# Attention values at half the bytes through DRAM, late weights loaded group by group, and a layer norm shared between GpSimd and VectorE

## The diff under test

The value rows in DRAM shrink from 2 x 128 to 128 floats (the zeros between the heads are no longer stored), and a window's read takes 64 floats a row in place of 128. VectorE's clearing of the rows' buffer goes, ScalarE writes a block's values in one operation, and GpSimd places a tile's windows by two copies of 64 partitions. The loads of the three weight arrays move from before group 2 to after groups 2, 3 and 4, one each. GpSimd waits for the end of more of its own operations. In the experts' stage GpSimd normalises blocks 2, 3 and 4 and adds the gate's bias; VectorE normalises the other five, and routes block 0 ahead of the low parts from block 2 on.

```diff
-        v_rows, v_windows = m.sb("v_rows", [P, 2, TB, 2, E]), m.sb("v_windows", [P, 2, WINDOWS, E])
+        v_rows, v_windows = m.sb("v_rows", [P, 2, TB, E]), m.sb("v_windows", [P, 2, WINDOWS, E // 2])
...
-                    rows = bass.AP(v_dram.tensor, first * 2 * E + e * E, [[2 * E, KWIN], [SUBQ * 2 * E, WINDOWS], [1, E]])
+                    rows = bass.AP(v_dram.tensor, first * E + e * (E // 2), [[E, KWIN], [SUBQ * E, WINDOWS], [1, E // 2]])
...
-            for r, (first, shared) in zip(raw, (("Wg", "Sg"), ("Wu", "Su"), ("Wd", "Sd"))):
-                sp.dma_start(r[:, NPAIR:NU, :], drams[shared]).then_inc(late_loaded, 16)
-                sp.dma_start(r[:, 0:NPAIR, :], drams[first]).then_inc(late_loaded, 16)
             for n in range(2, GROUPS):
                 place(n)
                 place_windows(n)
+                if n < 5:
+                    r, first, shared = raw[n - 2], ("Wg", "Wu", "Wd")[n - 2], ("Sg", "Su", "Sd")[n - 2]
+                    sp.dma_start(r[:, NPAIR:NU, :], drams[shared]).then_inc(late_loaded, 16)
+                    sp.dma_start(r[:, 0:NPAIR, :], drams[first]).then_inc(late_loaded, 16)
...
-                heads = v_windows[:, n % 2, buf * NSUB:(buf + 1) * NSUB, :].rearrange("p j (g r w) -> p (j g) r w", g=NG, r=2)
-                pool.tensor_copy(slots[:, :, 0:3:2, :], heads).then_inc(v_done, 1)
+                for e in range(2):
+                    rows = slice(e * KWIN, (e + 1) * KWIN)
+                    slots = vw[rows, buf * NSUB * NG:(buf + 1) * NSUB * NG, :].rearrange("p s (r w) -> p s r w", w=16)
+                    heads = v_windows[rows, n % 2, buf * NSUB:(buf + 1) * NSUB, :].rearrange("p j (g r d) -> p (j g) r d", g=NG, r=2)
+                    pool.tensor_copy(slots[:, :, 0:3:2, e * D:(e + 1) * D], heads).then_inc(v_done, 1)
+                    pool.wait_ge(v_done, ONE + tile * 2 + e + 1)
...
-                for e in range(2):
-                    places = v_rows[:, k % 2, :, e, :].rearrange("p t (h w) -> p t h w", w=2 * D)[:, :, :, e * D:(e + 1) * D]
-                    heads = bank.rearrange("p (t e h d) -> p t e h d", t=TB, e=2, d=D)[:, :, e, :, :]
-                    last = act.activation(places, heads, ACT.Copy, scale=1 / ASCALE)
-                last.then_inc(v_taken, 1)
+                act.activation(v_rows[:, k % 2, :, :].rearrange("p t e -> p (t e)"), bank, ACT.Copy, scale=1 / ASCALE).then_inc(v_taken, 1)
...
-            dve.memset(v_rows[:, :, :, :, :], 0.0).then_inc(a_done, 1)
...
+    ON_POOL = (2, 3, 4)
...
+            def normalise(k):
+                pool.wait_ge(xn_ready, ONE + k)
+                pool.wait_ge(turned_ready, ONE + k - 1)
+                for j in range(TB):
+                    t = k * TB + j
+                    last = pool.tensor_scalar(xn[:, k % 2, j, :], x[:, t, :], mv[:, t, 0:1], rstd[:, t:t + 1], ALU.subtract, ALU.mult)
+                last.then_inc(xn_ready, 1)
...
+            for k in ON_POOL:
+                normalise(k)
+                choose(k - 2)
+            for k in range(ON_POOL[-1] - 1, NBLK):
+                choose(k)
...
-                if k == 3:
+                if k == ON_POOL[-1]:
                     turn_weights(0)
...
-            for k in range(NBLK):
+            low_turned(0)
+            low_turned(1)
+            for piece in range(PIECES):
+                route(0, piece)
+            for k in range(2, NBLK):
                 low_turned(k)
-                if k < NBLK - 2:
-                    normalise(k + 2)
-                if k > 0:
-                    choose(k - 1)
-                if k == 1:
-                    for piece in range(PIECES):
-                        route(0, piece)
-            choose(NBLK - 1)
+                if k + len(ON_POOL) < NBLK:
+                    normalise(k + len(ON_POOL))
```

More of the change, by code:

```diff
@@ L257, in place_windows @@
                 if n > 1:
-                    sp.wait_ge(v_done, ONE + (n - 1) * GT)
+                    sp.wait_ge(v_done, ONE + (n - 1) * GT * 2)
                 for e in range(2):
-                    rows = bass.AP(v_dram.tensor, first * 2 * E + e * E, [[2 * E, KWIN], [SUBQ * 2 * E, WINDOWS], [1, E]])
+                    rows = bass.AP(v_dram.tensor, first * E + e * (E // 2), [[E, KWIN], [SUBQ * E, WINDOWS], [1, E // 2]])
                     sp.dma_start(v_windows[e * KWIN:(e + 1) * KWIN, n % 2, :, :], rows).then_inc(v_placed, 16)
             def clear_rows(first, rows):
-                zeros = drams["zero_f32"][0:rows * 2 * E].rearrange("(r e) -> r e", e=2 * E)
+                zeros = drams["zero_f32"][0:rows * E].rearrange("(r e) -> r e", e=E)
                 sp.dma_start(v_dram[first:first + rows, :], zeros).then_inc(out_loaded, 16)
@@ L309, in place_values @@
                     pool.wait_ge(att_ready, ONE + tile - GT + 1)
-                slots = vw[:, buf * NSUB * NG:(buf + 1) * NSUB * NG, :].rearrange("p s (r w) -> p s r w", w=16)
-                heads = v_windows[:, n % 2, buf * NSUB:(buf + 1) * NSUB, :].rearrange("p j (g r w) -> p (j g) r w", g=NG, r=2)
-                pool.tensor_copy(slots[:, :, 0:3:2, :], heads).then_inc(v_done, 1)
+                for e in range(2):
[4 more added lines that the diff above has]
+                    pool.wait_ge(v_done, ONE + tile * 2 + e + 1)
             def add_out(k):
@@ L317, in add_out @@
                 pool.tensor_tensor(xt, xt, c["a_out"][:, :][:, None, :].broadcast_to([P, TB, E]), ALU.add).then_inc(bias_added, 1)
+                pool.wait_ge(bias_added, ONE + k + 1)
             clear(0)
@@ L322, in _ @@
             clear(2)
+            pool.wait_ge(cleared, ONE + 6)
             for tile in range(B * NQT):
@@ L325, in _ @@
                 if tile == 0:
-                    pool.wait_ge(a_done, ONE + 3)
+                    pool.wait_ge(a_done, ONE + 2)
                 if tile < EARLY:
@@ L336, in _ @@
                     pool.tensor_scalar(src[:, units, :], src[:, units, :], scale, None, ALU.mult).then_inc(scaled, 1)
+                    pool.wait_ge(scaled, ONE + i + 1)
                 i = tile - LOW_AT
@@ L341, in _ @@
                     pool.tensor_tensor(parts[:, units, 1, :], src[:, units, :], parts[:, units, 0, :], ALU.subtract).then_inc(split_low, 1)
+                    pool.wait_ge(split_low, ONE + i + 1)
         @block.tensor
@@ L411, in attend @@
                 last.then_inc(den_ready, 1)
-                pe.wait_ge(v_done, ONE + tile + 1)
+                pe.wait_ge(v_done, ONE + (tile + 1) * 2)
                 for pp in range(2):
@@ L464, in _ @@
             turn_x(1)
-            pe.wait_ge(a_done, ONE + 2)
+            pe.wait_ge(a_done, ONE + 1)
             project(LEFT, QCOLS, bank_q, 0)
@@ L477, in _ @@
             pe.wait_ge(v_taken, ONE + EARLY)
-            pe.wait_ge(a_done, ONE + 3)
+            pe.wait_ge(a_done, ONE + 2)
             pe.wait_ge(const_loaded, ONE + 4 * 16)
@@ L508, in take_values @@
                 act.wait_ge(v_ready, ONE + k + 1)
-                if k < 2:
-                    act.wait_ge(a_done, ONE + 1)
-                for e in range(2):
-                    places = v_rows[:, k % 2, :, e, :].rearrange("p t (h w) -> p t h w", w=2 * D)[:, :, :, e * D:(e + 1) * D]
-                    heads = bank.rearrange("p (t e h d) -> p t e h d", t=TB, e=2, d=D)[:, :, e, :, :]
-                    last = act.activation(places, heads, ACT.Copy, scale=1 / ASCALE)
-                last.then_inc(v_taken, 1)
+                act.activation(v_rows[:, k % 2, :, :].rearrange("p t e -> p (t e)"), bank, ACT.Copy, scale=1 / ASCALE).then_inc(v_taken, 1)
                 if k > 0:
@@ L519, in take_values @@
                 rows = v_dram[LEFT + k * BLK:LEFT + (k + 1) * BLK, :].rearrange("(t p) e -> p t e", p=P)
-                act.dma_start(rows, v_rows[:, k % 2, :, :, :].rearrange("p t e w -> p t (e w)")).then_inc(v_written, 16)
+                act.dma_start(rows, v_rows[:, k % 2, :, :]).then_inc(v_written, 16)
             def split(piece):
@@ L1242, in feed_forward @@
         logits = up
-        chain, chosen = m.sem("chain", "dve"), m.sem("chosen", "dve")
+        chain, chosen = m.sem("chain", "dve"), m.sem("chosen", "pool")
         var_ready, std_ready = m.sem("var_ready", "dve"), m.sem("std_ready", "act")
@@ L1324, in _, with choose @@
             m.start(pool, "pool")
+            def normalise(k):
[5 more added lines that the diff above has]
+                last.then_inc(xn_ready, 1)
+            def choose(k):
+                pool.wait_ge(logits_read, ONE + k + 2)
+                at = slice(k * TB, (k + 1) * TB)
+                pool.tensor_tensor(choice[:, at, :], scores[:, at, :], c["gate_bias"][:, :][:, None, :].broadcast_to([P, TB, NEXP]),
+                                   ALU.add).then_inc(chosen, 1)
+            for k in ON_POOL:
[3 more added lines that the diff above has]
+                choose(k)
             for unit in range(UNITS):
@@ L1487, in normalise @@
             def normalise(k):
```

(5 more changed lines are left out.)

## The computation

```python
x = x + attn_a(layernorm(x))   # 16 heads of 8, mask: own chunk and 25 keys to the left
x = x + ffn(layernorm(x))
x = x + attn_b(layernorm(x))   # softmax over the heads
x = x + ffn(layernorm(x))
...
def ffn(x):                    # 32 experts of width 64
    scores = sigmoid(x @ gate_w.T)
    choice = scores + gate_bias            # best 2 of 4 groups, then best 8 experts
    w = 2.5 * scores[top8] / (sum(scores[top8]) + 1e-20)
    return sum(w * mlp_of_expert(x)) + mlp_shared(x)
```

## The kernel as it stood

| what | value |
|---|---|
| median of 3 runs | 2039.27 us (2033.71 to 2040.03) |
| the profiled execution's own time | 2041.47 us |
| its span | 2039.7 us |
| busy TensorE | 1922.7 us (94%) |
| busy VectorE | 1726.2 us (85%) |
| busy GpSimd | 1512.7 us (74%) |
| busy ScalarE | 1242.0 us (61%) |
| mean granted TensorE clock | 0.966 |

### Its profile

The page is one execution under the profiler, slowest core; times in us unless marked ns, Lnnn a source line. Parts: engine busy times, 40 slices in busy tenths (PEclk is TensorE's granted clock), DMA queues, the critical chain, the costliest instruction groups (busy, mean ns, idle before and its releaser), DMA issues. The chain is left out here.

```text
span 2039.7 us, 54384 instructions
## 1 busy us (share of the span) xinstructions
PE 1922.7 (94%) x21688; PEld 1277.0 (63%) x21688; DVE 1726.2 (85%) x2642; ACT 1242.0 (61%) x2225; POOL 1512.7 (74%) x1104
## 2 busy tenths in 40 slices
PE   5888799999889999999999999999999998899998
PEld 3566554444357777777777777777777776544443
DVE  6656688887689999999999999999999997788876
ACT  4446456666546666666666666666666665566665
POOL 5126035555359999999999999999999997256565
PEclk8989889999879999999999999999999999799999
DMA  7755167857120000000000000000000000578763
GB/s 194 205 126 128 31 125 132 157 126 134 68 79 13 14 9 18 9 14 14 13 15 9 17 10 14 13 11 16 6 10 6 9 6 2 87 157 152 131 130 60
DMA packets 119885, 125.83 MB, mean 62 GB/s; under 512 B 32208, under 2 KB 82272, under 8 KB 118896
## 3 DMA queue, kind: packets, MB, share of 16 engines
q1 hardware_dynamic: 114112, 117.65, 27.5%
q10 hardware_dynamic: 5520, 4.70, 0.8%
HBM read 101.71 MB, written 20.69 MB: 60 GB/s over the span
## 5 line engine op out<-in xcount | busy, mean ns | idle before, releaser
L1098 DVE TENSOR_REDUCE head_shift<-head_score 128x64 bf16<-128x1024 f32 x512 | 624.4, 1220 | 80.7 <-PE head_score L882 68.6
L1055 ACT ACTIVATE head_ex<-head_score 128x1024 f32<-128x1024 f32 x512 | 524.7, 1025 | 185.4 <-PE head_score L904 183.7
L839 POOL TENSOR_TENSOR head_half<-head_ex 128x1024 f32<-128x1024 f32 x256 | 604.1, 2360 | 40.7 <-ACT head_ex L1055 40.7
L1332 POOL TENSOR_TENSOR ffn_sw<-ffn_sg,ffn_wide 128x512 f32<-128x512 f32 x256 | 324.6, 1268 | 300.2 <-ACT ffn_sg L1443 283.0
L1105 DVE TENSOR_TENSOR head_ex<-head_ex,head_recp 128x1536 f32<-128x1536 f32 x256 | 446.7, 1745 | 4.2 <-ACT head_recp L1027 4.2
L914 PE MATMUL head_den<-head_half,c_ident 128*128 128x128 f32 x3072 | 385.4, 275 | 2.4 <-POOL head_half L840 2.4
L914 PEld LDWEIGHTS head_den<-head_half,c_ident 128*128 128x128 f32 x3072 | 363.4, 192 | 6.0 <-POOL head_half L840 2.6
L846 POOL TENSOR_TENSOR head_ex<-head_ex,head_recip 128x512 f32<-128x512 f32 x256 | 328.6, 1284 | 21.3 <-ACT head_recip L1029 12.9
L904 PE MATMUL head_score<-head_shift,c_identb 128*128 128x512 bf16 x1024 | 309.9, 384 | 17.9 <-DVE head_shift L1098 11.7
L882 PE MATMUL head_score<-att_b_HB,att_b_GR 96*128 96x256 f16 x2048 | 310.9, 274 | 1.1 <-issue 0.6
L897 PE MATMUL head_outp<-head_ex,att_b_vs 128*32 128x128 f32 x8192 | 276.5, 276 | 0.6 <-DVE head_ex L1105 0.6
(11 more groups left out here) (264 smaller groups left out, 2466.3 us busy)
## 6 DMA issues: line engine op xcount, KB each, us to landing
ffn_wide<-pair_weights SPq DMA_DIRECT2D x256, 256.0 KB, 9.7
band_v_windows<-a_values SPq DMA_DIRECT2D x24, 384.0 KB, 6.5
att_b_vs<-in_zero_f SPq DMA_DIRECT2D x2, 2176.0 KB, 9.0
a_values<-band_v_rows ACTq DMA_DIRECT2D x8, 512.0 KB, 5.7
a_keys<-band_parts_k SPq DMA_DIRECT2D x12, 295.5 KB, 2.8
att_a_HB<-a_keys SPq DMA_DIRECT2D x48, 73.9 KB
a_queries<-band_parts_q SPq DMA_DIRECT2D x12, 271.5 KB, 3.1
att_a_GR<-a_queries SPq DMA_DIRECT2D x12, 271.5 KB
```

The source lines that it names most:

```text
L839: ch.link(pool.tensor_tensor(hf, e[:, 0:8, :], e[:, 8:16, :], ALU.add))
L1055: act.activation(ex[:, kt % RING, :, h * QS:(h + 1) * QS], score[:, h, :, :].rearrange("p k (a w) -> p (k a) w", a=NH // 2), ACT.Exp, scal ...
L1098: dve.tensor_reduce(shift[:, h, :], score[:, h, :, :].rearrange("p k (a w) -> p w k a", a=NH // 2), AX.XY, ALU.max, negate=True).then_inc( ...
L1332: pool.tensor_tensor(sw[:, unit % 2, :], sg[:, unit % 2, :], wide[:, k % 2, i, :], ALU.mult).then_inc(sw_ready, 1)
```

## Measured

The kernel after takes 2013.61 us (median of 5 runs, 2012.15 to 2014.44); the kernel before took 2036.48 us beside it (5 runs).

What follows compares the result with a forecast made beforehand. In the band TensorE was taken as nearly always busy, losing only short waits; in the experts' opening it waits for routing. 2039.3 - 5 (band) - 6 (openings) = 2028 us, with 2016 to 2040 in 8 of 10.

Steps and rivals of the forecast that it cites:

- The step that failed: Band's value windows, 384 KB and 6.5 us a transfer: half the bytes in as many pieces was expected to shrink that little.
- The term of 5 us for the band: Banded attention, first 238 us: 5 us saved, from the late 3.5 us and part of the issue waits, cause unread.
- two late waits "at one group's start": Band: TensorE waits 3.5 us for late queries and 3.6 us more; loads spread one array a group should mostly remove them.
- The experts' opening: Layer norm opening both experts' stages: GpSimd normalising blocks 2 to 4 inside the routing wait saves 3.0 us twice, 6 us.
- The forecast's way to a slower kernel: Band: three loads in steady tiles bring four more TensorE stops of 3.5 us, giving 2047 us; chance of slower 0.07.

## Afterwards

### Why the forecast had the direction and missed the size

The change halves the bytes of the attention's values through DRAM, spreads the late weight loads over three groups, and shares the experts' layer norm between GpSimd and VectorE. It took the kernel from 2036.5 to 2013.6 us, ratio 0.9883; the forecast was 2028 us, 11 us faster than a first median of 2039.3.

**The main cause is the bytes of the value window reads.** Put back alone, the window reads at 384 KB a transfer, in the same number of pieces, cost 12.2 us; all of the values' part put back costs 14.5 us, and the late loads put back ahead of group 2 only 0.4 us (each uncertain by some 4 us). TensorE's stops in the band that are marked "issue" go with late instructions. All of the 29 longer stops marked "issue" (over half a microsecond) in the traces of before, after and the two kernels with full value reads end 1.2 to 1.6 us after a 16 KB instruction packet has landed, and 23 of them stand in the middle of a run of like operations behind one semaphore wait, at an operation that waits for no semaphore. In the kernel with only the reads widened, no such packet started for 5.5 us while the queue of the window reads, with the queries and keys ahead of them, held the 16 engines at 94.5% of their time, and the stop at that place was 3.44 us in place of 1.80. The Trainium skill ("Runtime: NRT & Kernel Launch", Instruction fetch mechanics) states that an engine's instructions are refilled in blocks of 16 KiB, 256 instructions, over a DMA queue of the sequencer's own, at a cost that is mostly hidden. The trace agrees on the block: the page's 172 packets hold 2.82 MB, 16 KB each, and 172 x 256 = 44,032 is close to TensorE's 43,376 products and weight loads. On the cost the measurement decides: nine stops of over half a microsecond, 16 us in all, in the band of before. That the packet was asked for early and waited in the queue is inferred from these times; the trace has no record of the request.

**The step that failed: the forecast held that a transfer of value windows, "with half the bytes, but as many pieces", would "shrink little", and gave the halved bytes no term in its sum.** A window transfer went from 6.5 to 4.6 us, and a single piece, by its records from 110 to 210 us, from a mean of 44.5 ns at 512 bytes to 26.5 ns at 256 (medians 46 and 22). Time went more with bytes than with pieces. The Trainium skill ("DMA: Bandwidth & Descriptors", Specifications) puts the smallest transfer for full rate at 512 bytes; by that rule the smaller pieces lose part of what the halving gives. The trace agrees in part: by the means a byte cost 0.087 ns in the larger pieces and 0.103 ns in the smaller, by the medians 0.09 ns in both. What the forecast did not see, by the times above, is who else gains from the freed DMA engines: the instruction packets, and with them TensorE.

**The term of 5 us for the band was mis-sized.** It was made of the 3.5 us for which TensorE waits for late queries and 1.5 us of the stops marked "issue". The same difference in the traces is 23.9 us, and about 18.5 us in the medians, 22.9 less the 4.4 of the two openings, as the profiled execution of before was 5 us over its median. Two things were missing. The stops were priced at their own length, and the clock behind them was not: before had a mean granted clock of 0.92 from 70 to 200 us, about 21 us at 1.2 GHz, in which up to half is lost, beside 10.5 us of stops in the same stretch; after stayed at 2.4 GHz. All 14 falls of the clock in the band (60 us to its end) in the traces of before and of the two kernels with full value reads came during a stop or at most 2.2 us after its end, but not every stop was followed by one. And nearly all of the stops marked "issue" were left out of the sum as of unknown cause, though there are 16 us of them in the band of before, and the place of most of them, in the middle of a run of products, already said that no data wait was meant.

**The forecast had two late waits "at one group's start" go with the spread loads; they went, but not by the spreading alone, and they were not one thing.** In before they stand 68 us apart, and the second is a stop marked "issue", no wait for queries:

```profile
68.75 1.05 PE L376 MATMUL band_score<-att_a_HB,att_a_GR 96*32 96x256 f16 x16 [3.54 <-DMA att_a_GR<-a_queries]
...
137.30 1.04 PE L376 MATMUL band_score<-att_a_HB,att_a_GR 96*32 96x256 f16 x16 [3.62 <-issue]
```

With the loads put back ahead of group 2 and the values still halved, the wait for queries was 1.6 us in place of 3.5 in before, and the time moved by 0.4 us. That the late loads hurt more together with the full value traffic, where they would be worth about 6 us, is worked out from two prices with noise of that order; it was not run and is not shown.

**The experts' opening was right in kind, but 3.3 us in place of 6 (4.4 by the traces).** The forecast had GpSimd normalise three blocks while VectorE routes the first one, so that TensorE turns them inside its wait of 3.94 us for the routing. That wait is filled as expected. But it was taken that GpSimd's slower norm hides behind the routing. GpSimd takes 3.13 us a block against VectorE's 1.11, so blocks 2 to 4 are turned every 3.53 us and not every 2.45, which gives back 0.7 to 0.9 us three times in each of the two stages.

**The forecast's way to a slower kernel did not come about.** Three loads, each in a tile that else runs steadily, were to bring four more stops of 3.5 us; after has stops marked "issue" of 6 us in all in the band, and the longest is 1.8 us.

### What to carry to other kernels

A stop of TensorE marked "issue" in the middle of a run of like products points to late instructions: look at what the queues carried just ahead, cut bytes there even where no engine waits for the data, and look whether the clock fell behind each stop, since its price is then more than its length. When a norm moves to a slower engine to fill a wait, compare its time per block with the pace of the engine that takes the blocks, not only with the length of the wait.

### What was not expected of the hardware

- Reads of 256-byte pieces took 0.6 of the time of reads of 512-byte pieces, in as many pieces: means of 26.5 and 44.5 ns.
- TensorE's stops come back at the same places of the program in different kernels, not always with the same length: 6 products left of 64 at 101.85 us in after (1.80 us), at 105.42 with the reads widened (3.44 us), and at 105.78 with the values at full bytes (1.80 us).
- GpSimd's normalisation of a block of four 128x128 tiles, with a mean and a factor for each partition, took 3.13 us, 2.8 times VectorE's 1.11.
